# A graph layer on one core: other block widths, a table of places and adds placed by pieces at the start

## The chip, the cores and the metric

One core of a Trainium2 chip. The metric is the device time of one execution in microseconds; smaller is better. The core has TensorE (PE in the profile; PEld its weight loads), VectorE (DVE), ScalarE (ACT), GpSimd (POOL) and SyncE (SP, here the queue that issues the loads), each with an instruction stream of its own that runs in order; semaphores tie them together.

## The reference

With an 8192 x 8192 adjacency matrix and 8192 x 128 features:

```
deg  = sum(adj, axis=0) + 1
dinv = deg ** -0.5
out  = (dinv[:, None] * adj * dinv[None, :]) @ (x @ weight) + x @ self_weight + bias
out  = relu(out) + x
out  = layernorm(out) * gamma + beta
```

All of it is 32-bit float. The matrix is 268 MB, so nearly all traffic is its loading; nearly all arithmetic is adj @ (dinv * x).

## The kernel before, in words

The matrix is cut into **blocks** of columns (WIDTHS: 192, 256, then 22 of 352) and each block into four **chunks** of 2048 rows, numbered n = 0 to 95 through all blocks; odd blocks run through the chunks backwards (chunk_of), so that the last chunk of a block and the first of the next have the same rows. A **group** is 32 columns: 6, 8 or 11 a block.

- **SP** (L204 to L216) loads each chunk in four **pieces** of 512 rows (L214), and ahead of the fourth chunk of a block that block's rows of x (L200, called in L211). A chunk lies at its place in a ring of 78 units of 512 elements (a chunk of g groups takes g units); before a load that reuses a place, SP waits for the products of the last chunk that lay there (OVER, L207). All waits and loads of SP are in one queue, in order.
- **VectorE** (L508 to L516) transposes every piece in place in 32 x 32 squares (turn, L488); for the first EARLY = 3 blocks it also sums the last half chunk of a block by columns (end_sums, L505). After the turn of chunk n it **adds** finished products of an earlier chunk m from PSUM to agg (add: L497 a copy where the rows are fresh, else L499): m + 5 = n for m < 8, else m + 6 (adds_after, L90).
- **ScalarE** (L428, in column_sums) sums the columns of every chunk group by group: 512 elements a sum for the first three chunks, 256 for each half of the fourth; in the first EARLY blocks the second half of the fourth is VectorE's.
- **POOL** (L246 to L294) copies x to the four quarters of the partitions, adds up the column sums to degrees (L249 to L274; the step at L259 needs the last of the sums), raises them to the power -0.5 (L279) and scales x with them (L285), in three parts: groups 0 and 1 first. After block EARLY it issues five loads of constants (L318).
- **TensorE** (products, L353 to L367): for each group four products, one for each quarter of 32 partitions; weights are the scaled x, 32 x 128, the moving side 32 x 512 of the chunk. A product is two instructions. A block's first product waits for its scaled x. Chunks write two PSUM banks in turn, by chunk number odd or even (side_of): before a chunk may write its bank, the add of the chunk that was there before has to be done (L394). The fourth chunk of a block and the first of the next are summed up in the same bank without an add between them.
- The tail, with the last three chunks mixed in, computes the products with weight and self_weight, the relu and the normalisation.

The order on each engine is written out by hand, by these tables alone; there is no planner.

Of the kernel before, what the change touches and what calls it, by code (L numbers as in the profile page):

```python
# [12 lines left out]
SQ = 32  # L13
QUARTERS = P // SQ
BANK = 512
TILES = BANK // SQ
CHUNKS = 4
RING = 156 * 1024 // 4
LANDINGS = 10
PIECES = 4  # L20
PIECE = TILES // PIECES
PARTS = CHUNKS + 1
CUTS = (0, 2, 5)
WIDE = 352
WIDTHS = [192, 256] + [WIDE] * 22
EARLY = 3
FAST = 2
EPS = 1e-5

# [1 line left out]
def gcn_kernel(nc, x, adj, weight, self_weight, bias, gamma, beta, out):  # L31
    N, D = x.shape
    assert D == P and N == CHUNKS * TILES * P and sum(WIDTHS) == N and len(WIDTHS) % 2 == 0
    BLOCKS = len(WIDTHS)
    LAST = BLOCKS - 1
    SEQ = BLOCKS * CHUNKS
    FIRST = [sum(WIDTHS[:k]) for k in range(BLOCKS)]
    GROUPS = [w // SQ for w in WIDTHS]
    MOST = max(GROUPS)
# [20 lines left out]
    def is_added(n):  # L60
        return n < SEQ - CHUNKS and not continues(n + 1)
# [12 lines left out]
        return chunk_of(n) % 2  # L74

    PLACE, OVER = [], []
    cursor = 0
    for n in range(SEQ + CHUNKS):  # L80
        size = TILES * (WIDTHS[n // CHUNKS] if n < SEQ else WIDE)
        if cursor + size > RING:
            cursor = 0
        below = [m for m in range(n) if PLACE[m][0] < cursor + size and cursor < PLACE[m][1]]
        OVER.append(max(below) if below else None)
        PLACE.append((cursor, cursor + size))
        cursor += size

    def adds_after(n):
        return [m for m in range(SEQ - CHUNKS) if is_added(m) and m + (5 if m < 2 * CHUNKS else 6) == n]  # L90

    SUMS = [g * (PARTS - 1 if k < EARLY else PARTS) for k, g in enumerate(GROUPS)]
    SUMS_BEFORE = [sum(SUMS[:k]) for k in range(BLOCKS + 1)]

    with ExitStack() as ctx:
# [29 lines left out]
        def slot(n):  # L125
            return store[:, PLACE[n][0]:PLACE[n][1]]

        def chunk_store(n):
            w = WIDTHS[n // CHUNKS]
            return slot(n)[:, :TILES * w].rearrange("p (t c) -> p t c", t=TILES)  # L130
# [12 lines left out]
        bank = [ctx.enter_context(nc.psum_tensor(f"bank{i}", [P, QUARTERS, BANK], F32)) for i in range(2)]  # L143
# [10 lines left out]
        landed = [[sem(f"landed{i}_{p}") for p in range(PIECES)] for i in range(LANDINGS)]  # L154
        copied = sem("copied")
        x_loaded = [sem(f"x_loaded{i}") for i in range(2)]
        transposed = sem("transposed")
        summed = sem("summed")
        end_summed = sem("end_summed")
# [30 lines left out]
        def visits(n):  # L190
            return n // LANDINGS + 1
# [45 lines left out]
        def _(pool):  # L237
# [6 lines left out]
            def degrees(k):  # L244
                par, n = k % 2, GROUPS[k]
                lo, hi = slice(0, SQ), slice(SQ, 2 * SQ)  # L246
                bottom, top = slice(0, 2 * SQ), slice(2 * SQ, P)
                pool.wait_ge(summed, SUMS_BEFORE[k] + (CHUNKS - 1) * n)
                step(nc.gpsimd.tensor_tensor(first_sum[:, 0, 0:n], partial[:, par, 0, 0:n],  # L249
                                             partial[:, par, 1, 0:n], ALU.add))  # L250
                pool.wait_ge(folding, steps[0])
                step(nc.gpsimd.tensor_tensor(first_sum[:, 1, 0:n], first_sum[:, 0, 0:n],
                                             partial[:, par, 2, 0:n], ALU.add))
                pool.wait_ge(folding, steps[0])
                step(nc.gpsimd.tensor_scalar(first_sum[lo, 1, 0:n], first_sum[lo, 1, 0:n], 1.0, None, ALU.add))
                pool.wait_ge(summed, SUMS_BEFORE[k + 1])
                if k < EARLY:
                    pool.wait_ge(end_summed, k + 1)
                step(nc.gpsimd.tensor_tensor(row_sum[:, 0, 0:n], partial[:, par, 3, 0:n],  # L259
                                             partial[:, par, 4, 0:n], ALU.add))  # L260
                pool.wait_ge(folding, steps[0])
                step(nc.gpsimd.tensor_tensor(row_sum[:, 1, 0:n], row_sum[:, 0, 0:n], first_sum[:, 1, 0:n], ALU.add))
                pool.wait_ge(folding, steps[0])
                step(nc.gpsimd.tensor_copy(upper[bottom, 0:n], row_sum[top, 1, 0:n]))
                pool.wait_ge(folding, steps[0])
                step(nc.gpsimd.tensor_tensor(folded[bottom, 0:n], row_sum[bottom, 1, 0:n], upper[bottom, 0:n], ALU.add))
                pool.wait_ge(folding, steps[0])
                step(nc.gpsimd.tensor_copy(second[lo, 0:n], folded[hi, 0:n]))
                pool.wait_ge(folding, steps[0])
                step(nc.gpsimd.tensor_tensor(degree[lo, 0:n], second[lo, 0:n], folded[lo, 0:n], ALU.add))  # L270
                pool.wait_ge(folding, steps[0])
                step(nc.gpsimd.tensor_copy(degree[hi, 0:n], degree[lo, 0:n]))
                pool.wait_ge(folding, steps[0])
                step(nc.gpsimd.tensor_copy(degree[top, 0:n], degree[bottom, 0:n]))  # L274
                pool.wait_ge(folding, steps[0])
# [35 lines left out]
            for k in range(BLOCKS):  # L311
                copies(k)
                degrees_and_scale(k)
                if k == EARLY:
                    for dst, src in ((w_sb, weight[:, :]), (ws_sb, self_weight[:, :]),
                                     (bias_sb, bias.partition_broadcast(P)), (gamma_sb, gamma.partition_broadcast(P)),
                                     (beta_sb, beta.partition_broadcast(P))):
                        pool.dma_start(dst, src).then_inc(const_loaded, 16)  # L318
# [33 lines left out]
        def _(pe):  # L352
# [16 lines left out]
            def self_and_agg(f):  # L369
# [18 lines left out]
                    mm = nc.tensor.matmul(aggw_ps[u][:, b * D:b * D + D], agg[:, s, rows], w_sb, start=True, stop=True)  # L388
                mm.then_inc(aggw_done, 1)

            for n in range(SEQ - CHUNKS + 1):
                if not continues(n) and n >= 2:
                    m = max(m for m in range(n) if side_of(m) == side_of(n))
                    pe.wait_ge(added, ADDS_BEFORE[m + 1])  # L394
                products(n, range(GROUPS[n // CHUNKS]))

            n, every = SEQ - CHUNKS + 1, GROUPS[LAST]
# [5 lines left out]
            for j in (2, 3):  # L403
                n, f = SEQ - CHUNKS + j, 4 * j - 6
# [13 lines left out]
        def _(act):  # L418
# [14 lines left out]
            for n in range(SEQ):  # L433
                k, i = divmod(n, CHUNKS)
                if i == 0 and k >= 2:
                    act.wait_ge(dinv_ready, 2 * (k - 1))
                if i < CHUNKS - 1:
                    column_sums(n, slice(0, TILES), i, (n + 1) * PIECES)
                else:
                    column_sums(n, slice(0, TILES // 2), i, n * PIECES + PIECES // 2)  # L440
                    if k >= EARLY:
                        column_sums(n, slice(TILES // 2, TILES), i + 1, (n + 1) * PIECES)

            bias_b = bias_sb.unsqueeze(1).to_broadcast([P, OUT_TILES, D])
# [35 lines left out]

        @block.vector
        def _(dve):
            def turn(n):
                w = WIDTHS[n // CHUNKS]
                for p in range(PIECES):
                    dve.wait_ge(landed[n % LANDINGS][p], 16 * visits(n))
                    here = slot(n)[:, p * PIECE * w:(p + 1) * PIECE * w]
                    nc.vector.transpose(here, here).then_inc(transposed, 1)  # L488

            def add(n):  # L490
                s = chunk_of(n)
                dve.wait_ge(multiplied, n + 1)
                if ADDS_BEFORE[n] > 0:
                    dve.wait_ge(added, ADDS_BEFORE[n])
                ps, rows = by_rows(bank[side_of(n)][:, :, :]), agg_rows(s)
                if FRESH[n]:
                    nc.vector.tensor_copy(rows, ps).then_inc(added, 1)  # L497
                else:
                    nc.vector.tensor_tensor(rows, rows, ps, ALU.add).then_inc(added, 1)  # L499

            def end_sums(n):
                k = n // CHUNKS
                dve.wait_ge(transposed, (n + 1) * PIECES)
                halves = chunk_store(n)[:, TILES // 2:, :].rearrange("p t (g r) -> p g t r", r=SQ)
                nc.vector.tensor_reduce(partial[:, k % 2, PARTS - 1, 0:GROUPS[k]], halves,  # L505
                                        AX_XY, ALU.add).then_inc(end_summed, 1)

            for n in range(SEQ):  # L508
                turn(n)
                if n < EARLY * CHUNKS and n % CHUNKS == CHUNKS - 1:  # L510
                    end_sums(n)
                for m in adds_after(n):
                    add(m)
            for n in range(SEQ, SEQ + CHUNKS):
                for m in adds_after(n):
                    add(m)  # L516

            def turn_x(j):
# [113 lines left out]
```

## Time and profile before

| | us |
|---|---|
| three runs: median (lowest to highest) | 993.27 (992.34 to 993.78) |
| the profiled execution | 993.05 |
| its span, first to last instruction | 991.3 |
| granted clock of TensorE, mean over the span | 0.981 |

| engine | busy us | share |
|---|---|---|
| PE | 923.5 | 93% |
| DVE | 831.0 | 84% |
| ACT | 718.9 | 73% |
| POOL | 297.4 | 30% |

The profile is of one execution. Times in its views count from the start of the span. "Idle before <-X" names what ended an engine's wait. In merged rows of a timeline, "x4" is the number of instructions that the row puts together, and its second number the time they take together. The clock of TensorE is shown as a share of 2.4 GHz: 1.00 or 0.50.

### The profile page before, as it was taken

The page shows a single profiled execution, that of the slowest core. Times are in us where ns is not written, and L with a number is a line of the kernel's source. Part 1 is how long each engine was busy: PE and PEld are TensorE (multiplying, and loading weights), DVE is VectorE, ACT ScalarE, POOL GpSimd, SP SyncE. Part 2 cuts the span into 40 slices and gives each one's busy share as a digit, 9 for nine tenths or more (in the row PEclk, how much of TensorE's full clock was granted, in tenths as well). Part 3 has the DMA queues.
Part 4 walks back from the last instruction along what each step waited for, and adds up shares of the span by engine and source line. Part 5 has one row for each costly group of instructions (what it writes and reads, how often), then busy time and mean ns, then how long its engine had stood idle before and what let it go on. Part 6 is the DMA issues. An engine that isn't in the chain of part 4 may idle for free.

```text
span 991.3 us, 21515 instructions
## 1 busy us (share of the span) xinstructions
PE 923.5 (93%) x8448; PEld 434.0 (44%) x8448; DVE 831.0 (84%) x720; ACT 718.9 (73%) x2607; POOL 297.4 (30%) x490
## 2 busy tenths in 40 slices
PE   0888999999999999999999999999999999999971
PEld 0333444444444444444444444444444444445560
DVE  6999969889789888789888789888789888856687
ACT  5666968977868868868777877877877777741564
POOL 1233143133133133124124123223222232230676
PEclk9988999999999999999999999999999999999986
DMA  9999799988999889988889899899889998997122
GB/s 295 345 384 394 253 315 314 331 303 296 334 294 318 319 294 333 311 297 327 305 307 324 302 320 307 300 330 306 307 318 298 322 316 294 325 211 156 33 60 79
DMA packets 255174, 286.95 MB, mean 289 GB/s; under 512 B 39952, under 2 KB 252944, under 8 KB 255072
## 3 DMA queue, kind: packets, MB, share of 16 engines
q1 hardware_dynamic: 254912, 285.24, 85.6%
q8 instruction: 66, 1.08, 0.4%
q0 software_dynamic: 160, 0.33, 0.2%
q14 instruction: 36, 0.29, 0.1%
HBM read 281.35 MB, written 4.19 MB: 288 GB/s over the span
## 4 chain that ended last, share of the span: by engine, by line
PE 86%; DVE 8%; SPq 1%; issue 1%; ACT 1%; POOL 1%; DMA 1%; DVEq 0%; ACTq 0%; POOLq 0%
PE bank L362 85%; DVE store L488 3%; SPq L214 1%; DVE store L557 1%; DVE agg L497 1%; ACT store L465 1%; PE bank L379 1%; DMA store<-in_adj_dram 1%; DVE agg L530 1%; PE bank L388 1%; DVE shift L548 1%; DVE partial L505 0%; ACT store L457 0%; DVE mean_var L537 0%; DVE store L606 0%
## 5 line engine op out<-in xcount | busy, mean ns | idle before, releaser
L362 PE MATMUL bank<-store,xs 32*128 32x512 f32 x8192 | 889.6, 592 | 40.1 <-POOL xs L285 37.8
L428 ACT ACTIVATE junk<-store 128x512 bf16<-128x512 f32 (+1 forms) x1255 | 665.9, 532 | 202.5 <-DVE store L488 119.2
L488 DVE STREAM_TRANSPOSE store<-store 128x1408 f32<-128x1408 f32 (+2 forms) x384 | 601.3, 1587 | 121.5 <-DMA store<-in_adj_dram 114.3
L362 PEld LDWEIGHTS bank<-store,xs 32*128 32x128 f32 x8192 | 401.7, 186 | 520.8 <-issue 476.4
L428 ACT ACTIVATION_READ_ACCUMULATOR junk<-store 128x1 f32 x1255 | 235.1, 187 | 0.0
L499 DVE TENSOR_TENSOR agg<-agg,bank 128x2048 f32<-128x2048 f32 x65 | 146.3, 2250 | 2.5 <-PE bank L362 2.5
L293 POOL COPY xs<-xs 32x1408 f32<-32x1408 f32 (+2 forms) x24 | 31.5, 1313 | 331.9 <-DMA xs<-in_x_dram 331.9
L285 POOL TENSOR_TENSOR xs<-xs,dinv 128x256 f32<-128x256 f32 (+3 forms) x72 | 67.1, 946 | 3.8
L279 POOL TENSOR_TENSOR dinv<-degree,minus_half 128x2 f32<-128x2 f32 (+3 forms) x48 | 59.0, 1230 | 1.9
L259 POOL TENSOR_TENSOR row_sum<-partial 128x11 f32<-128x11 f32 (+2 forms) x24 | 5.0, 207 | 180.0 <-ACT junk L428 171.0
L465 ACT ACTIVATE store<-store,shift,rstd 128x128 f32<-128x128 f32 x64 | 26.4, 482 | 26.4 <-DVE shift L548 26.4
L249 POOL TENSOR_TENSOR first_sum<-partial 128x11 f32<-128x11 f32 (+2 forms) x24 | 5.0, 210 | 105.2 <-ACT junk L428 105.2
L295 POOL COPY xs<-xs 64x1408 f32<-64x1408 f32 (+2 forms) x24 | 31.6, 1318 | 1.5
L557 DVE SCALAR_TENSOR_TENSOR store<-bank,dinv_out,store 128x128 f32<-128x128 f32 x64 | 18.0, 344 | 16.6 <-PE bank L388 12.5
L334 POOL TENSOR_TENSOR rstd<-var_eps,minus_half 128x4 f32<-128x4 f32 x16 | 16.2, 1015 | 47.0 <-DVE var_eps L543 47.0
L451 ACT ACTIVATE bank<-bias_sb 128x512 f32<-128x512 f32 x16 | 9.5, 601 | 22.2 <-DVE agg L530 21.7
L379 PE MATMUL bank<-ws_sb,store 128*128 128x128 f32 x128 | 19.6, 300 | 6.3 <-ACT bank L451 6.3
L379 PEld LDWEIGHTS bank<-ws_sb,store 128*128 128x128 f32 x128 | 16.6, 202 | 14.7 <-issue 9.7
L457 ACT ACTIVATE store<-bank 128x512 f32<-128x512 f32 x16 | 9.4, 585 | 15.7 <-PE bank L379 15.7
L388 PE MATMUL bank<-w_sb,agg 128*128 128x128 f32 x128 | 18.4, 291 | 0.1
L343 POOL TENSOR_TENSOR store<-store,beta_sb 128x512 f32<-128x512 f32 x14 | 18.1, 1295 | 1.1
L339 POOL TENSOR_TENSOR store<-store,gamma_sb 128x512 f32<-128x512 f32 x14 | 17.7, 1265 | 0.0
(33 smaller groups left out, 146.9 us busy)
## 6 DMA issues: line engine op xcount, KB each, us to landing
store<-in_adj_dram SPq DMA_DIRECT2D x352, 704.0 KB, 7.1
store<-in_adj_dram SPq DMA_DIRECT2D x16, 512.0 KB, 8.9
store<-in_adj_dram SPq DMA_DIRECT2D x16, 384.0 KB, 7.2
store<-in_x_dram SPq DMA_DIRECT2D x16, 256.0 KB, 4.8
out_dram<-store SPq DMA_DIRECT2D x16, 256.0 KB, 2.3
xs<-in_x_dram SPq DMA_DIRECT2D x22, 176.0 KB, 2.7
xs<-in_x_dram SPq DMA_DIRECT2D x1, 128.0 KB, 8.8
xs<-in_x_dram SPq DMA_DIRECT2D x1, 96.0 KB, 6.9
```

Source lines behind the costliest of these rows:

```text
L279: nc.gpsimd.tensor_tensor(dinv[:, g0 + a:g0 + b], degree[:, a:b], minus_half[:, a:b], ALU.pow).then_inc(dinv_ready, 1)
L285: nc.gpsimd.tensor_tensor(xs[:, par, a:b, :], xs[:, par, a:b, :], d, ALU.mult).then_inc(scaled, 1)
L293: nc.gpsimd.tensor_copy(xs[SQ:2 * SQ, par, 0:n, :], xs[0:SQ, par, 0:n, :]).then_inc(copied, 1)
L295: nc.gpsimd.tensor_copy(xs[2 * SQ:P, par, 0:n, :], xs[0:2 * SQ, par, 0:n, :]).then_inc(copied, 1)
L362: mm = nc.tensor.matmul(to[:, q, :], xs[strip, k % 2, g, :], tiles[strip, :, SQ * g:SQ * g + SQ], start=g == 0 and not continues(n), stop= ...
L379: mm = nc.tensor.matmul(self_ps[u][:, b * D:b * D + D], x_t[j][:, rows], ws_sb, start=False, stop=True, skip_group_check=True)
L388: mm = nc.tensor.matmul(aggw_ps[u][:, b * D:b * D + D], agg[:, s, rows], w_sb, start=True, stop=True)
L428: nc.scalar.activation(junk[:, count[0] % 2, 0:size].rearrange("p (t r) -> p t r", r=SQ), chunk_store(n)[:, tiles, SQ * g:SQ * g + SQ], AC ...
L465: last = nc.scalar.activation(res[u][:, b, :], pre[u][:, b, :], ACT.Identity, scale=rstd[u][:, b:b + 1], bias=shift[u][:, b:b + 1])
L488: nc.vector.transpose(here, here).then_inc(transposed, 1)
L499: nc.vector.tensor_tensor(rows, rows, ps, ALU.add).then_inc(added, 1)
L557: last = nc.vector.scalar_tensor_tensor(pre[u][:, b, :], aggw_ps[f % 2][:, b * D:b * D + D], dinv_out[:, tile:tile + 1], pre[u][:, b, :], ...
```

## The change

Five things change together.

1. The first blocks are 224, 288 and 288 wide (7, 9 and 9 groups); 21 blocks of 352 follow. There are 1024 groups of products in all, as before.
2. The places of chunks 0 to 13 come from a table, the later ones go round seven places of 11 units. By this, loads wait for these products (chunk <- chunk): 9 <- 1, 10 <- 3, 11 <- 4, 12 <- 5, then n <- n - 7. Before: 8 and 9 without a wait, 10 <- 1, 11 <- 3, then n <- n - 7.
3. VectorE sums the last half chunk of blocks 0, 1 and 3 in place of 0, 1 and 2; ScalarE does block 2's.
4. An add is placed after a piece, not after a chunk: add m after piece 3 of chunk m + 6, but add 0 after piece 3 of chunk 5, add 1 after piece 2 of chunk 7, add 9 after piece 1 of chunk 15, and add 13 after piece 3 of chunk 18. Before, adds 0 to 6 came after chunk m + 5.
5. Ahead of its first real products, and once 23 column sums are done (chunks 0 to 2 and two groups of chunk 3), TensorE runs twenty products on chunk 0's data into bank 0. The first real product of the bank overwrites what they leave.

The constants are loaded after block 4 instead of block 3. The diff, cut to its core:

```diff
-WIDTHS = [192, 256] + [WIDE] * 22
-EARLY = 3
+WIDTHS = [224, 288, 288] + [WIDE] * 21
+END_SUMS = (0, 1, 3)
+FIRST_PLACES = (0, 7, 14, 21, 28, 37, 47, 57, 68, 3, 13, 23, 33, 44)
+PLACES, PHASE = 7, 5
+LATER = (6, 3)
+SOONER = {0: (5, 3), 1: (6, 2), 9: (6, 1), 13: (5, 3)}
+WARM = 5
+WARM_AFTER = 2
...
     for n in range(SEQ + CHUNKS):
-        size = TILES * (WIDTHS[n // CHUNKS] if n < SEQ else WIDE)
-        if cursor + size > RING:
-            cursor = 0
...
+        wide = WIDTHS[n // CHUNKS] // SQ if n < SEQ else MOST
+        g = FIRST_PLACES[n] if n < len(FIRST_PLACES) else (n - len(FIRST_PLACES) + PHASE) % PLACES * MOST
+        a, b = (v * TILES * SQ for v in (g, g + wide))
...
-    def adds_after(n):
-        return [m for m in range(SEQ - CHUNKS) if is_added(m) and m + (5 if m < 2 * CHUNKS else 6) == n]
+    def adds_after(n, p):
+        return [m for m in range(SEQ - CHUNKS) if is_added(m)
+                and (m + SOONER.get(m, LATER)[0], SOONER.get(m, LATER)[1]) == (n, p)]
...
-                if k == EARLY:
+                if k == CHUNKS:
                     for dst, src in ((w_sb, weight[:, :]), (ws_sb, self_weight[:, :]),
...
+            pe.wait_ge(summed, SUMS_BEFORE[0] + (CHUNKS - 1) * GROUPS[0] + WARM_AFTER)
+            for i in range(WARM):
+                for q in range(QUARTERS):
+                    strip = slice(SQ * q, SQ * q + SQ)
+                    nc.tensor.matmul(bank[0][:, q, :], chunk_store(0)[strip, 0, 0:D], chunk_store(0)[strip, :, 0:SQ],
+                                     start=True, stop=True, skip_group_check=True)
...
-                    if k >= EARLY:
+                    if k not in END_SUMS:
                         column_sums(n, slice(TILES // 2, TILES), i + 1, (n + 1) * PIECES)
...
             for n in range(SEQ):
-                turn(n)
-                if n < EARLY * CHUNKS and n % CHUNKS == CHUNKS - 1:
-                    end_sums(n)
-                for m in adds_after(n):
-                    add(m)
+                for p in range(PIECES):
+                    turn(n, p)
+                    if p == PIECES - 1 and n % CHUNKS == CHUNKS - 1 and n // CHUNKS in END_SUMS:
+                        end_sums(n)
+                    for m in adds_after(n, p):
+                        add(m)
```

## Rows read from the trace of the kernel before

**Rows 1.** The page: busy time, share of the span and instructions of TensorE.

```profile
PE 923.5 (93%) x8448; PEld 434.0 (44%) x8448; DVE 831.0 (84%) x720; ACT 718.9 (73%) x2607; POOL 297.4 (30%) x490
```

**Rows 2.** The chain of waits from 91 us on: start us, us, what.

```profile
91.35 811.18 PE bank L362 x7536
```

**Rows 3.** Waits of TensorE, whole span: us in total, times, longest us.

```profile
PE bank L362 <- POOL xs L285: 37.8, 3, 29.6
```

**Rows 4.** Timeline of TensorE from 0 to 90: start us, us.

```profile
29.59 23.39 PE L362 MATMUL bank<-store,xs 32*128 32x512 f32 x192 [29.59 <-POOL xs L285]
57.15 30.13 PE L362 MATMUL bank<-store,xs 32*128 32x512 f32 x256 [4.17 <-POOL xs L285]
```

**Rows 5.** Stretches of 2 us: length, PE busy (x), granted clock, DMA share, GB/s.

```profile
52.00:54.00 2.00, 0.98 (x12) 1.00 1.06 398
54.00:56.00 2.00, 0.00 (x0) 0.79 1.06 397
60.00:62.00 2.00, 2.00 (x16) 0.50 1.06 395
62.00:64.00 2.00, 2.00 (x24) 1.00 1.07 395
```

**Rows 6.** Timeline of VectorE from 0 to 130: start us, us.

```profile
4.43 0.98 DVE L488 STREAM_TRANSPOSE store<-store 128x768 f32<-128x768 f32 x1 [4.43 <-DMA store<-in_adj_dram]
...
16.48 0.98 DVE L488 STREAM_TRANSPOSE store<-store 128x768 f32<-128x768 f32 x1 [0.23 <-DMA store<-in_adj_dram]
18.19 0.98 DVE L488 STREAM_TRANSPOSE store<-store 128x768 f32<-128x768 f32 x1 [0.72 <-DMA store<-in_adj_dram]
...
23.13 0.98 DVE L488 STREAM_TRANSPOSE store<-store 128x768 f32<-128x768 f32 x1 [0.21 <-DMA store<-in_adj_dram]
24.15 1.75 DVE L505 TENSOR_REDUCE partial<-store 128x6 f32<-128x1536 f32 x1
...
35.27 1.25 DVE L488 STREAM_TRANSPOSE store<-store 128x1024 f32<-128x1024 f32 x1 [0.27 <-DMA store<-in_adj_dram]
...
44.36 2.25 DVE L497 COPY agg<-bank 128x2048 f32<-128x2048 f32 x1
46.53 4.60 DVE L488 STREAM_TRANSPOSE store<-store 128x1024 f32<-128x1024 f32 x4
51.17 2.29 DVE L505 TENSOR_REDUCE partial<-store 128x8 f32<-128x2048 f32 x1
...
84.53 3.09 DVE L505 TENSOR_REDUCE partial<-store 128x11 f32<-128x2816 f32 x1
...
89.73 18.43 DVE L488 STREAM_TRANSPOSE store<-store 128x1408 f32<-128x1408 f32 x12
```

**Rows 7.** GB/s in 40 slices of 0 to 60; the issue at 39.24 and its us to landing.

```profile
GB/s 0 113 355 346 327 328 326 325 326 327 327 266 320 327 330 346 348 348 349 349 346 350 348 348 350 348 344 229 347 350 350 364 395 399 396 400 397 399 395 401
...
39.24 1.42 SPq L214 DMA_DIRECT2D store<-in_adj_dram  x1
...
store<-in_adj_dram SPq DMA_DIRECT2D x1, 512.0 KB, 10.2
```

**Rows 8.** Timeline of ScalarE, block 0: a sum of 512 elements, one of 256.

```profile
21.66 0.61 ACT L428 ACTIVATE junk<-store 128x512 bf16<-128x512 f32 x1
...
23.29 0.40 ACT L428 ACTIVATE junk<-store 128x256 bf16<-128x256 f32 x1
```

**Rows 9.** Timelines of POOL and VectorE from 128 to 160: first constant, longest wait.

```profile
132.78 0.79 POOL L318 DMA_DIRECT2D w_sb<-in_L_gnn_weight_dram  x1
...
143.46 1.65 DVE L488 STREAM_TRANSPOSE store<-store 128x1408 f32<-128x1408 f32 x1 [2.78 <-DMA store<-in_adj_dram]
```

**Rows 10.** SP's longest wait; a held load's issue and its us to landing.

```profile
SPq L200 <- PE bank L362: 145.9, 21, 11.1
...
122.38 0.37 SPq L214 DMA_DIRECT2D store<-in_adj_dram  x1
...
store<-in_adj_dram SPq DMA_DIRECT2D x1, 704.0 KB, 4.7
```

More of the change, by code:

```diff
@@ L78, in gcn_kernel @@
     PLACE, OVER = [], []
-    cursor = 0
     for n in range(SEQ + CHUNKS):
-        size = TILES * (WIDTHS[n // CHUNKS] if n < SEQ else WIDE)
-        if cursor + size > RING:
-            cursor = 0
-        below = [m for m in range(n) if PLACE[m][0] < cursor + size and cursor < PLACE[m][1]]
-        OVER.append(max(below) if below else None)
-        PLACE.append((cursor, cursor + size))
-        cursor += size
-    def adds_after(n):
-        return [m for m in range(SEQ - CHUNKS) if is_added(m) and m + (5 if m < 2 * CHUNKS else 6) == n]
-    SUMS = [g * (PARTS - 1 if k < EARLY else PARTS) for k, g in enumerate(GROUPS)]
+        wide = WIDTHS[n // CHUNKS] // SQ if n < SEQ else MOST
+        g = FIRST_PLACES[n] if n < len(FIRST_PLACES) else (n - len(FIRST_PLACES) + PHASE) % PLACES * MOST
+        a, b = (v * TILES * SQ for v in (g, g + wide))
+        assert b <= RING
+        below = [m for m in range(n) if PLACE[m][0] < b and a < PLACE[m][1]]
+        OVER.append(max(below) if below else None)
+        PLACE.append((a, b))
+    def adds_after(n, p):
+        return [m for m in range(SEQ - CHUNKS) if is_added(m)
+                and (m + SOONER.get(m, LATER)[0], SOONER.get(m, LATER)[1]) == (n, p)]
+    SUMS = [g * (PARTS - 1 if k in END_SUMS else PARTS) for k, g in enumerate(GROUPS)]
     SUMS_BEFORE = [sum(SUMS[:k]) for k in range(BLOCKS + 1)]
@@ L256, in degrees @@
                 pool.wait_ge(summed, SUMS_BEFORE[k + 1])
-                if k < EARLY:
-                    pool.wait_ge(end_summed, k + 1)
+                if k in END_SUMS:
+                    pool.wait_ge(end_summed, END_SUMS.index(k) + 1)
                 step(nc.gpsimd.tensor_tensor(row_sum[:, 0, 0:n], partial[:, par, 3, 0:n],
@@ L482, in _, with turn @@
         def _(dve):
-            def turn(n):
+            def turn(n, p):
                 w = WIDTHS[n // CHUNKS]
[L485 to L488, printed above, removed]
+                dve.wait_ge(landed[n % LANDINGS][p], 16 * visits(n))
+                here = slot(n)[:, p * PIECE * w:(p + 1) * PIECE * w]
+                nc.vector.transpose(here, here).then_inc(transposed, 1)
             def add(n):
@@ L508, in _ @@
             for n in range(SEQ):
-                turn(n)
-                if n < EARLY * CHUNKS and n % CHUNKS == CHUNKS - 1:
-                    end_sums(n)
-                for m in adds_after(n):
-                    add(m)
-            for n in range(SEQ, SEQ + CHUNKS):
-                for m in adds_after(n):
+                for p in range(PIECES):
[4 more added lines that the diff above has]
+                        add(m)
+            for n in range(SEQ, SEQ + LATER[0]):
+                for m in adds_after(n, LATER[1]):
                     add(m)
```

## The prediction

> **What bounds the kernel now.** I read the page first. TensorE is busy for 93% of the span [rows 1], and in the chain of waits one unbroken piece of products, L362, lasts from 91.35 to 902.5 us: 811.18 us, 7536 matmuls [rows 2]. Eight matmuls are one group (four quarters, two instructions each), so a group takes 811.18 / 942 = 0.861 us, or 0.858 without the 2.7 us of a slow start told of below. There are 1024 groups whatever the widths are. Behind 91.35 there is nothing to win, except by stalling it; all that the change can give lies ahead of it.
>
> TensorE's waits put 37.8 us on three waits for the scaled x, the longest 29.6 [rows 3]. Its timeline shows them as 29.59 us before the first product, 4.17 between block 0 and block 1, and from 87.28 to 91.35, 4.07 [rows 4]. Each restart is slow as well: block 0's 24 groups take 23.39 us where 24 x 0.858 is 20.6, and block 1's 32 take 30.13 where 27.5 would do, so a restart costs about 2.7 us [rows 4]. The windows say why: in the wait after block 0 the granted clock falls to 0.50, the 1.2 GHz level, and is back at 1.00 (2.4 GHz) some 5 us after the products resume [rows 5]. The waits of 4.17 and 4.07 were long enough for that.
>
> Who is late? At 23.13 the last piece of block 0 is turned, a reduce of 1.75 us follows, and the first product starts 3.68 us after that ends [rows 4, 6]; the 3.68 is POOL's chain and is the same for every block. At block 1 the last reduce ends at 53.46 and the product starts at 57.15, again 3.69. So each start is: last piece landed, turned, reduced, then 3.7 us.
>
> **The change, part by part.** *Widths.* Block 0 has 7 groups for 6, block 1 nine for 8, block 2 nine for 11: more products to cover the next block's loading, but more bytes ahead of them. A piece of 768-byte rows lands every 12.05 / 10 = 1.205 us [rows 6]; the bandwidth row gives 327, 348 and 398 GB/s for rows of 768, 1024 and 1408 bytes [rows 7], which is 1.205, 1.505 and 1.81 us a piece. Rows of 896 and 1152 bytes do not occur. Between their neighbours lie 1.355 and 1.607, which I take. Bounds for 1152 bytes: 1.48 (the 398 GB/s already) and 1.655 (the slope from 768 to 1024 continued); for 896: 1.317 and 1.407 (at 348 and at 326 GB/s).
>
> Block 0 then ends landing 16 x 0.15 = 2.4 us later, with 0.1 for the larger x read: 25.6 instead of 23.1. Before, block 1's last piece landed at 39.24 + 10.2 = 49.4 [rows 7], that is 26.3 us after block 0's, 16 x 1.505 = 24.1 and 2.3 for its x read (the dip to 229 GB/s) and whatever else held it. After: 16 x 1.607 + 2.4 = 28.1, so the last piece of chunk 7 lands at 53.7 and the third at 52.1. The 2.3 may be as little as 1.0, since block 0's x read cost about 0.6 (the dip to 266 GB/s in a slice of 1.5 us is 0.3, its own 96 KB 0.3).
>
> *x ready for block 0:* 29.59 + 2.5, plus 0.13 for a wider transpose (0.98 at 768, 1.25 at 1024 columns) and 0.27 for a wider reduce (the reduces of 1536 and 2048 elements took 1.75 and 2.29 [rows 6]): 32.5.
>
> *Twenty products ahead.* They wait for 23 column sums. Chunk 2's last piece was turned at 19.17 [rows 6]; 12 pieces later by 0.15, and wider, it is 21.1; seven sums of 0.61 and two of 0.40 [rows 8] make it 26.2. Twenty products are five groups: 4.3 us, and 2.7 for the slow start, so they end at 33.2. The first real product starts there, at full clock, 0.7 us after x is ready. Chunks 0 to 2 take 3 x 7 x 0.858 = 18.0: they end at 51.2.
>
> *Adds placed by pieces.* This decides it. Chunk 3 writes the bank of chunk 1, so it waits for add 1 (L497). Before, that copy came after chunk 6, at 44.36 [rows 6], before TensorE needed it. Now it stands behind piece 2 of chunk 7, and VectorE's queue is in order: that piece lands at 52.1, is turned by 53.5 (1.38 us, between 1.25 and 1.65 [rows 6, 9]), and the copy takes 2.25. Chunk 3 starts at **55.8**, after a wait of 4.6 us, longer than both waits that lowered the clock. At the low clock it ends at 55.8 + 6.0 + 2.7 = 64.5.
> Queued behind the copy are piece 3 and the reduce: turned by 56.9, reduced (2304 elements, 2.56 us between 2.29 and 3.09 [rows 6]) by 59.5, scaled x at 63.1. That is before 64.5, so block 1 follows chunk 3 without a gap: the wait for x has moved ahead of chunk 3, and the slow start is mostly hidden by it.
>
> *Block 2's fourth sums go to ScalarE*, and its pieces are narrower. VectorE has no wait from 53.5 on: chunk 8, add 2 and chunk 9 by 71.9 (1.28 us a piece, between 4.60 / 4 and 18.43 / 12 [rows 6]). ScalarE then has 18 sums of 0.61 and 18 of 0.40, 18.3 us, and POOL 3.6: ready at 93.8. TensorE finishes block 1 at 64.5 + 36 x 0.858 = 95.4. Slack 1.6, cost nothing, and one for one beyond that.
> *Block 4:* from the end of chunk 13's products come add 13 (2.2), two transposes (3.1), 22 sums of 0.40 (8.8) and 3.7, together 17.8, against two chunks, 22 x 0.858 = 18.9. Slack 1.1.
> *The constants' five loads* move one block on. In the kernel before, POOL issued them at 132.8 and a piece then kept VectorE waiting 2.78 us [rows 9]. Block 4 with a slack of 1.1 could not hide that; block 5 has more, since its adds stay as they were. Cost nothing.
> *The table of places* lets SP's loads of chunks 10 and 11 start after chunks 3 and 4 (before: 1 and 3). A held load landed 4.7 us after its issue [rows 10]; chunk 4 ends at 72.2, so chunk 11 starts landing at about 77.6, and VectorE comes to it at 79.2. Slack 1.6, cost nothing.
>
> **Sum.** From chunk 3's first group to block 2's first there are 7 + 28 = 35 groups, 30.0 us. The kernel before starts its group 56 at 91.35 with a slow start still to come. The changed one has its only slow start inside the 35, and stands at group 56 at 55.8 + 30.0 = 85.8 apart from it. The slow starts cancel: 91.35 - 85.8 = **5.5 us** saved. The rest, tail included, is as before. The profiled execution took 993.05 us (span 991.3, the rest around it), the median of the three runs is 993.27: 993.05 - 5.5 = **987.5**. The twenty products are worth nothing here: without them chunk 2 would end at 32.5 + 2.7 + 18.0 = 53.2, still ahead of 55.8.
>
> **A rule against these rows.** The rows show 327, 348 and 398 GB/s as rows widen from 768 to 1408 bytes [rows 7]; as a mechanism, if 896 and 1152 bytes already moved at 398, pieces would take 1.153 and 1.482 us, piece 2 of chunk 7 would land 3.2 + 1.9 = 5.1 us sooner, and chunk 3 would wait 2.0 us from 48.7, with no fall of the clock, then block 1 until 58.0. The end: 58.0 + 24.0 (28 groups) against 91.35 + 2.7: 12.0 saved, 981.0. The Trainium skill, DMA: Bandwidth & Descriptors, Specifications, says that a transfer reaches line rate from 512 bytes on, which would make widths indifferent. The 327 GB/s of 768-byte rows speak against it, so this case gets 0.04.
>
> **Rivals.** (a) *The clock stays up* over the 4.6 us, and x at 63.1 is the bound: 1.4 less, 986.1. Against it: both waits of that size lowered it. 0.12. (b) *The thin slacks don't hold:* ScalarE brings block 2 or block 4 late by 1 to 3.5 us; 988.5 to 991.0. For it: both rest on interpolated or back-to-back times. 0.15. (c) *SP's in-order wait.* Chunk 10's loads, and all behind them, now wait for chunk 3, which itself waits for a landing. If held loads come more than 3.2 us later than I have them (both slacks of 1.6), TensorE idles before block 2, and the clock falls again (2.7). At 8.5 us late the end is 987.5 + 5.3 + 2.7 = 995.5, slower than before. SP's longest wait for products was 11.1 us [rows 10], but no row shows such a delay after its release. 0.06. (d) *Nothing changes:* the longer loading eats the whole gain, as it would if x and its neighbours held block 1 for 8 us instead of 2.4. 993. 0.05.
>
> **Numbers.** My own case has 0.58: 987.5, by the bounds above 983.7 (15 pieces at 1.48, 16 at 1.317, 1.0 for 2.3: 1.9 + 0.6 + 1.3) to 989.3 (0.7 + 0.8, and 0.3 for the transpose). The range 983.5 to 991.0 holds that, (a) and (b). A measurement of this kernel can tell about 0.2%, 2 us, from no change. Faster by more than that: my case, (a), the rule and most of (b), 0.86. Same 0.08, slower 0.06.
>
> **What would show it.** Right: TensorE's largest wait after the first is ended by L497's copy, near 51 to 56; granted clock 0.50 after it; no wait for x at blocks 1 and 2. Wrong: a wait for x at block 1 (clock stayed, or landing sooner), any wait of over 1 us at block 2 or 4, or a third piece of chunk 7 turned far from 52.

## The result, and the profile after

The changed kernel takes 985.31 us (median of 4 runs, 985.15 to 985.62) against 992.81 for the kernel before on the same chip: ratio 0.9924, 95% interval 0.9907 to 0.9941, or 7.5 us faster. That is inside the range given (983.5 to 991.0), on the side forecast, and 2.2 us below the number itself. The profiled execution took 985.29 us, its span is 983.4; the profiled one of before took 993.05, so the two traces to be compared differ by 7.8 us.

TensorE's timeline of the changed kernel up to 170 us (start us, us; the counterpart of [rows 4]):

```profile
24.27 6.27 PE L406 MATMUL bank<-store 32*128 32x512 f32 x40 [24.27 <-ACT junk L446]
30.37 18.30 PE L371 MATMUL bank<-store,xs 32*128 32x512 f32 x168
51.74 9.62 PE L371 MATMUL bank<-store,xs 32*128 32x512 f32 x72 [3.07 <-DVE agg L514]
61.61 44.92 PE L371 MATMUL bank<-store,xs 32*128 32x512 f32 x416 [0.25 <-POOL xs L294]
107.28 17.45 PE L371 MATMUL bank<-store,xs 32*128 32x512 f32 x160 [0.76 <-DVE agg L516]
125.07 45.30 PE L371 MATMUL bank<-store,xs 32*128 32x512 f32 x416 [0.34 <-POOL xs L294]
```

L406 is the twenty products, L371 the real ones. Before, there were three starts, each after a wait for x: the two of [rows 4] and this one, from the same view:

```profile
91.35 39.11 PE L362 MATMUL bank<-store,xs 32*128 32x512 f32 x340 [4.07 <-POOL xs L285]
```

They have become one start and one larger wait, 3.07 us, ended by the copy of add 1 (L514), ahead of chunk 3. Block 1 follows chunk 3 with hardly a gap: its second part of x makes it wait 0.25 us. VectorE's timeline around the wait (the counterpart of [rows 6]), and POOL's last step for block 1's first x:

```profile
45.12 4.39 DVE L505 STREAM_TRANSPOSE store<-store 128x1152 f32<-128x1152 f32 x3 [0.77 <-DMA store<-in_adj_dram]
49.43 2.25 DVE L514 COPY agg<-bank 128x2048 f32<-128x2048 f32 x1
51.61 1.36 DVE L505 STREAM_TRANSPOSE store<-store 128x1152 f32<-128x1152 f32 x1
53.00 2.55 DVE L522 TENSOR_REDUCE partial<-store 128x9 f32<-128x2304 f32 x1
...
58.60 0.61 POOL L294 TENSOR_TENSOR xs<-xs,dinv 128x256 f32<-128x256 f32 x1
```

The third piece of chunk 7 is turned at 49.5, the copy ends at 51.7, TensorE resumes at 51.74; the fourth piece and the reduce stand in the queue behind the copy. Block 1's first x is ready at 59.2 and first used at 59.5. The clock in this wait, in stretches of 2 us (columns of [rows 5]):

```profile
48.00:50.00 2.00, 0.67 (x8) 1.00 1.08 389
50.00:52.00 2.00, 0.26 (x4) 0.91 1.08 389
52.00:54.00 2.00, 2.00 (x12) 0.50 1.09 392
54.00:56.00 2.00, 2.00 (x16) 0.74 1.09 390
```

It falls to 0.50 as products resume and is back near 55, sooner than the 5 us or so that followed a restart before. And the loading, GB/s in 40 slices of 0 to 60 (the counterpart of [rows 7]):

```profile
GB/s 0 139 376 379 379 379 379 379 378 379 381 340 362 379 379 392 389 389 391 392 384 389 391 392 388 377 389 297 362 389 390 392 388 391 390 392 397 370 388 275
```

Rows of 896 bytes move at 379 GB/s, where 768 moved at 327; rows of 1152 at 390, where 1024 moved at 348. A piece is 458,752 bytes / 379 = 1.21 us and 589,824 / 390 = 1.51 us: the times of the narrower pieces before, 1.205 and 1.505. The wider pieces landed in no more time.

**Where the time went.** Against 0.858 us a group, these times are lost. The first real product starts at 30.4 (before at 29.6). Ahead of chunk 3 it is 3.3 us (21.37 us between the starts, where 21 groups are 18.02), and 2.1 in the next nine groups (9.87 against 7.72: the slow start and the wait for x). The next two stretches lose 1.1 and 0.6, block 4 loses 0.4. Together that is 37.9 us. Before, 45.8 were lost: 29.6, then 7.0 and 6.7 by the same sums, then 2.5 in the slow start at 91.35. The difference is 7.9; the two profiled executions differ by 7.8.

### The profile page after: what moved, and what is told of

Same layout as the page of the kernel before. It is cut to its first block, busy times and chain, and to the rows that moved or that the text cites. A ratio compares the mean times of both kernels' runs of the same rounds, so it can differ in the third digit from the quotient of the medians.

```text
span 983.4 us, 21591 instructions
## 1 busy us (share of the span) xinstructions
PE 924.4 (94%) x8488; PEld 453.1 (46%) x8488; DVE 831.2 (85%) x720; ACT 718.2 (73%) x2603; POOL 297.4 (30%) x490
## 4 chain that ended last, share of the span: by engine, by line
PE 83%; DVE 7%; SPq 4%; POOL 2%; DMA 2%; issue 1%; ACT 1%; DVEq 0%; ACTq 0%; POOLq 0%
PE bank L371 81%; SPq L223 4%; DMA store<-in_adj_dram 2%; DVE store L505 2%; DVE store L575 1%; ACT store L483 1%; PE bank L388 1%; POOL dinv L288 1%; DVE agg L548 1%; DVE agg L516 1%; PE bank L397 1%; DVE shift L566 1%; DVE partial L522 1%; POOL xs L294 0%; ACT store L475 0%
## 5 line engine op out<-in xcount | busy, mean ns | idle before, releaser
L371 PE MATMUL bank<-store,xs 32*128 32x512 f32 x8192 | 884.8, 589 | 6.8 <-DVE agg L514 3.1
L371 PEld LDWEIGHTS bank<-store,xs 32*128 32x128 f32 x8192 | 418.9, 185 | 466.3 <-issue 451.2
L406 PE MATMUL bank<-store 32*128 32x512 f32 x40 | 6.3, 781 | 24.3 <-ACT junk L446 24.3
L397 PE MATMUL bank<-w_sb,agg 128*128 128x128 f32 x128 | 18.3, 290 | 0.1
```

Of the source, the lines that this page charges most:

```text
L371: mm = nc.tensor.matmul(to[:, q, :], xs[strip, k % 2, g, :], tiles[strip, :, SQ * g:SQ * g + SQ], start=g == 0 and not continues(n), stop= ...
```

## The experiments

Each edit is made to the changed kernel, if nothing else is said. All were timed against the kernel before on the same chip, whose medians were 992.6 to 992.8.

**The twenty products taken away** (`WARM = 0`). They compute nothing that the output uses.

> The changed kernel without the twenty products. Theory A (the wait for add 1 decides, the products ahead are worth nothing): chunk 0 starts cold at about 30.0, chunk 2 ends at about 50.7 instead of 48.7, the wait ahead of chunk 3 shrinks from 3.1 to about 1.1 us, the clock stays at 1.00, chunk 3 starts at 51.7 as before and block 1's third group at 61.6; time within 0.5 us of the changed kernel (985.3). Theory B (the slow start that they take away is gained): 2 to 2.7 us slower, 987.3 to 988.

985.46 us (5 runs; ratio 0.9927, 0.9913 to 0.9940): no change. Its TensorE:

```profile
30.32 20.02 PE L371 MATMUL bank<-store,xs 32*128 32x512 f32 x168 [30.32 <-POOL xs L294]
51.99 6.29 PE L371 MATMUL bank<-store,xs 32*128 32x512 f32 x56 [1.65 <-DVE agg L514]
59.54 2.00 PE L371 MATMUL bank<-store,xs 32*128 32x512 f32 x16 [1.25 <-POOL xs L294]
61.88 44.91 PE L371 MATMUL bank<-store,xs 32*128 32x512 f32 x416 [0.35 <-POOL xs L294]
```

Chunks 0 to 2 take 20.0 instead of 18.3 us, the wait ahead of chunk 3 is shorter (1.65), and block 1's third group starts at 61.9, with the products at 61.6. Theory A holds, but for a wait of 1.25 us for block 1's x that it did not have.

**The same products put into the kernel before** (the lines of the diff, with `WARM = 5`).

> The kernel before with the twenty products ahead, nothing else. Theory A (block 1's x decides): block 0 ends 2 to 3 us sooner, the wait for block 1's x grows by the same, block 1 still starts at 57.1: no change, within 0.7 us of before. Theory B (the slow start is gained): 2 to 2.7 us faster.

992.59 us (11 runs; 0.9999, 0.9990 to 1.0008): no change, as theory A had it.

```profile
30.78 20.82 PE L364 MATMUL bank<-store,xs 32*128 32x512 f32 x192
56.66 29.43 PE L364 MATMUL bank<-store,xs 32*128 32x512 f32 x256 [5.05 <-POOL xs L287]
```

Block 0 is 2.6 us shorter than in [rows 4]; block 1's start moves by only 0.5, and the wait for its x grows from 4.17 to 5.05.

**Add 1 three pieces sooner, after the last piece of chunk 6** (`1: (5, 3)` in SOONER), first with the products ahead, then without them.

> Add 1 back behind the last piece of chunk 6; the twenty products stay. Theory A (a wait has to come, and ahead of chunk 3 its slow start is hidden): chunk 3 starts at 48.7 without a wait, TensorE then waits about 2.5 us for block 1's x at about 57.2, and if the clock falls in it, the slow start is paid after it: 984.4 to 986.2, a gain of at most 1 us. Theory B (add 1 in front of the last piece only delays block 1): the whole 2.0 us that the last piece is turned sooner are gained, 983.3.

984.84 us (984.17 to 985.32; 0.9922, 0.9910 to 0.9935): inside theory A's band, and not told apart from the changed kernel. Theory B's 2.0 us are not there. With add 1 in its new place, VectorE turns all four pieces of chunk 7 behind it, and block 1's x is ready only 0.7 us sooner (58.5 against 59.2).

```profile
58.59 2.00 PE L371 MATMUL bank<-store,xs 32*128 32x512 f32 x16 [2.96 <-POOL xs L294]
```

After this wait of 2.96 us the clock was still at 1.00 (stretches of 2 us):

```profile
56.00:58.00 2.00, 0.00 (x0) 1.00 1.09 390
58.00:60.00 2.00, 1.41 (x15) 1.00 1.09 392
```

> Both together: no products ahead, add 1 behind the last piece of chunk 6. Theory A: chunk 0 starts cold at 30.0, chunk 3 ends at about 56.7, block 1's x comes at about 57.2, the wait is too short for the clock to fall, and 2.0 us are gained on the changed kernel: 983.3. Theory B (the products ahead are worth their slow start): slower than the kernel with add 1 early alone.

986.03 us (984.29 to 987.44; 0.9934, 0.9922 to 0.9947): a miss for theory A's 983.3. It is slower than with the products ahead, as theory B had it, but the two intervals overlap. Chunk 0 ends later without the products ahead, and VectorE's queue stands still 2.17 us for it at add 0:

```profile
39.09 2.29 DVE L514 COPY agg<-bank 128x2048 f32<-128x2048 f32 x1 [2.17 <-PE bank L371]
```

Block 1 starts at 60.00, after a wait of 2.95 us in which this time the clock did fall:

```profile
58.00:60.00 2.00, 0.00 (x1) 0.86 1.10 347
60.00:62.00 2.00, 2.00 (x12) 0.50 1.06 364
```

**Widths 224, 256, 320** (`WIDTHS = [224, 256, 320] + ...`).

> Blocks of 224, 256 and 320 in place of 224, 288 and 288. Theory S (a row of a load costs the same within steps of 256 bytes: 768 and 896 alike, 1024 and 1152 alike, 1280 like 1408): pieces of 1024-byte rows land every 1.505 us like those of 1152, so block 1's last piece lands at 49.6 as in the changed kernel; pieces of 1280-byte rows land every 1.81 us. Theory L (cost grows evenly between the steps that the kernel before showed, and 896 and 1152 were cheap by their place): 1280-byte rows every 1.66 to 1.71 us. Time by S: block 1 ends 3.4 us sooner on TensorE while block 2 is not ready sooner: 2 to 5 us slower than the changed kernel.

989.12 us (0.9965, 0.9953 to 0.9978), 3.8 slower than the change. Its GB/s in 40 slices of 0 to 60, and VectorE at chunk 7:

```profile
GB/s 0 119 378 379 379 378 381 380 376 381 379 334 352 378 380 363 348 348 348 349 351 349 349 348 352 350 345 251 333 350 348 351 364 360 366 361 369 359 364 364
...
47.99 1.25 DVE L505 STREAM_TRANSPOSE store<-store 128x1024 f32<-128x1024 f32 x1 [0.25 <-DMA store<-in_adj_dram]
```

The rates are 379 for 896 bytes, 348 for 1024 and 364 for 1280: a 1280-byte piece is 655,360 / 364 = 1.80 us, the time of 1408 bytes. That is theory S. The third piece of chunk 7 lands at 48.0 here and at 48.1 in the changed kernel (whose three turns end at 49.5, the last taking 1.38), so block 1's 288 columns cost no more landing time than 256. The time lies in the forecast band, but the largest of the added waits of TensorE is for an add within block 1, not for block 2's x:

```profile
76.05 15.41 PE L371 MATMUL bank<-store,xs 32*128 32x512 f32 x128 [2.86 <-DVE agg L514]
```

**Constants back after block 3** (`if k == 3`).

> The changed kernel with the five loads of constants back after block 3. Theory A (they collide with the loads of chunks 18 and 19, and block 4, which has no slack, pays): TensorE waits 1 to 4 us more ahead of block 4, 986.3 to 989.3, more if the clock falls in that wait. Theory B (VectorE waits for chunk 13's products there anyway and hides them): 985.3 within 0.5.

985.57 us (0.9929, 0.9916 to 0.9943): no change, theory B. VectorE waits for chunk 13's products (second row) by 1.20 us here, and by the same 1.20 us in the changed kernel:

```profile
139.75 2.25 DVE L516 TENSOR_TENSOR agg<-agg,bank 128x2048 f32<-128x2048 f32 x1
143.20 2.29 DVE L516 TENSOR_TENSOR agg<-agg,bank 128x2048 f32<-128x2048 f32 x1 [1.20 <-PE bank L371]
```

**Blocks and places alone** (no products ahead, `SOONER = {m: (5, 3) for m in range(8)}`, `END_SUMS = (0, 1, 2)`, constants after block 3), and **each of the two schedules alone put back**: the adds (`SOONER` as here) and the sums (`END_SUMS = (0, 1, 2)`).

> Only the widths and the table of places: no products ahead, adds after whole chunks as before (m + 5 for m under 8, then m + 6), the early sums of blocks 0, 1 and 2, constants after block 3. Theory A (the blocks carry the gain, by rows of 896 and 1152 bytes that land as fast as those of 768 and 1024): 985.5 to 988, what is lost against the changed kernel lying ahead of blocks 3 and 4. Theory B (the placed adds and sums carry it): over 990.

> The changed kernel with its adds after whole chunks as before (m + 5 for m under 8, then m + 6); widths, places, early sums, products ahead and constants as changed. Theory A (VectorE's queue waits for products at adds 2, 4 and 5, as in the run of blocks and places alone, and add 9 stands behind the whole of chunk 15): 1 to 4 us slower than the changed kernel, 986.3 to 989.3, shown as waits of VectorE for TensorE at 70 to 80 us and waits of TensorE at chunk 10. Theory B (only the early sums matter): 985.3 within 0.7.

> The changed kernel with the early sums of blocks 0, 1 and 2 instead of 0, 1 and 3. Theory A (block 3's fourth sums on ScalarE come 3 us later than VectorE's): TensorE waits about 3 us ahead of block 3, and the clock may fall there: 987.5 to 991. Theory B (block 2 ready sooner makes up for it): 985.3 within 0.7.

The three take 990.40 us (10 runs, 989.06 to 993.6; 0.9982, 0.9970 to 0.9994), 987.67 (0.9951, 0.9937 to 0.9964) and 988.64 (0.9962, 0.9950 to 0.9975). Blocks and places alone give 2.3 of the 7.5 us, so the theory that they carry the gain missed, though five of the ten runs lie below 990 (widths and places were not tried one without the other). Adds as before cost 2.3 and sums as before 3.2 us against the changed kernel on the same chip (985.41, below), both within their theory A; 2.3, 2.3 and 3.2 together are 7.8, near the whole. TensorE in the first of the three, whose profiled execution was a long one, 993.30:

```profile
60.11 49.61 PE L371 MATMUL bank<-store,xs 32*128 32x512 f32 x432 [2.93 <-POOL xs L294]
111.61 8.01 PE L371 MATMUL bank<-store,xs 32*128 32x512 f32 x72 [1.88 <-DVE agg L516]
119.91 8.01 PE L371 MATMUL bank<-store,xs 32*128 32x512 f32 x72 [0.30 <-DVE agg L516]
130.03 20.52 PE L371 MATMUL bank<-store,xs 32*128 32x512 f32 x172 [2.10 <-POOL xs L294]
```

The waits come back: for block 1's x at 60, for an add at 111 and for block 3's x at 130. VectorE's queue, in the same kernel, around adds 4 and 5:

```profile
71.18 2.29 DVE L514 COPY agg<-bank 128x2048 f32<-128x2048 f32 x1 [2.47 <-PE bank L371]
73.39 5.14 DVE L505 STREAM_TRANSPOSE store<-store 128x1152 f32<-128x1152 f32 x4
78.90 2.29 DVE L516 TENSOR_TENSOR agg<-agg,bank 128x2048 f32<-128x2048 f32 x1 [0.37 <-PE bank L371]
```

An add placed too soon stands still in front of transposes whose data is there: chunk 10's last piece had landed at 67.72, and the copy in front of its transposes waited for products until 71.18. With the adds alone as before it is the same, and the price comes later, at an add:

```profile
67.47 2.29 DVE L514 COPY agg<-bank 128x2048 f32<-128x2048 f32 x1 [1.19 <-PE bank L371]
...
57.70 32.88 PE L371 MATMUL bank<-store,xs 32*128 32x512 f32 x288 [3.10 <-POOL xs L294]
117.55 52.64 PE L371 MATMUL bank<-store,xs 32*128 32x512 f32 x488 [2.16 <-DVE agg L516]
```

Block 1 starts at 57.70 there, before the 59.5 of the changed kernel. So by these traces the 2.3 us of the adds are not earned at chunk 3, where the prediction looked, but by the later adds. With the sums as before, block 2's reduce delays an add instead (VectorE at 80.6, TensorE at 85.4), and block 3's x waits for ScalarE, by 1.39 and 0.66 us, less than the 3 expected:

```profile
80.59 2.55 DVE L522 TENSOR_REDUCE partial<-store 128x9 f32<-128x2304 f32 x1
83.06 2.28 DVE L516 TENSOR_TENSOR agg<-agg,bank 128x2048 f32<-128x2048 f32 x1
...
85.39 39.06 PE L371 MATMUL bank<-store,xs 32*128 32x512 f32 x360 [1.99 <-DVE agg L516]
125.84 2.00 PE L371 MATMUL bank<-store,xs 32*128 32x512 f32 x16 [1.39 <-POOL xs L294]
128.50 41.85 PE L371 MATMUL bank<-store,xs 32*128 32x512 f32 x384 [0.66 <-POOL xs L294]
```

**A first part of three groups** (`CUTS = (0, 3, 6)`), then the same without the products ahead, beside the changed kernel once more.

> The changed kernel with x scaled in parts of 3, 3 and the rest instead of 2, 3 and the rest. Theory A (the second part comes 2.4 to 2.7 us after the first, and two groups cover only 1.7: blocks 1, 3 and 4 lose 0.5, 0.6 and 0.4 us at their third group): these three waits go, a wait of at most 0.4 ahead of a block's first group may come, 984.0 to 984.8. Theory B (the first part is 0.4 later and every block start pays it): 985.3 to 986.5.

> x scaled in parts of 3, 3 and the rest, and no products ahead. Theory A (the products ahead are worth nothing, and without them the wait ahead of chunk 3 is 1 to 2 us, too short for the clock to fall): 983.3 to 984.5, as with them. Theory B (they are worth their slow start once the third-group waits are gone): 985.5 or more.

> The changed kernel once more, beside the others on the same chip: 985.3 within 0.7. By the theory that a wait of 3.1 us ahead of chunk 3 lowers the clock in some executions and not in others, its times spread over about 1.7 us.

The times are 984.07 us (983.33 to 984.31; 0.9916, 0.9900 to 0.9931), 983.53 (4 runs, 983.32 to 983.70; 0.9908, 0.9894 to 0.9921), and for the changed kernel again 985.41 (5 runs, 985.11 to 985.74; its spread is 0.6, not the 1.7 that I expected). The last two ran on the same chip and do not overlap: the version with three groups and no products ahead is 1.9 us faster than the change, the lowest median of all. Its TensorE waits twice after the start, and then no more up to 170 us:

```profile
30.52 20.10 PE L371 MATMUL bank<-store,xs 32*128 32x512 f32 x168 [30.52 <-POOL xs L294]
52.03 6.29 PE L371 MATMUL bank<-store,xs 32*128 32x512 f32 x56 [1.41 <-DVE agg L514]
59.93 110.61 PE L371 MATMUL bank<-store,xs 32*128 32x512 f32 x1028 [1.60 <-POOL xs L294]
```

With the products ahead the second wait is 1.61 us, where at most 0.4 was expected; the waits at the third groups are gone as theory A had it.

## Why the prediction was right, and where it was off

*The deciding wait* was where it was put: chunk 3, for add 1, behind the third piece of chunk 7. The forecast's 55.8 for the start of chunk 3 was 51.74, its wait of 4.6 us was 3.07, and the clock fell as forecast. Block 1's x came before TensorE needed it, by 0.3 us where the forecast had 1.4, but for its second part. By the prediction's own signs this is its case, with two marks against it: a small wait for x in block 1, and a third piece of chunk 7 that was turned at 49.5, where the sum has 53.5.

*The term mis-sized* is the landing of a piece. I interpolated 1.355 and 1.607 us for rows of 896 and 1152 bytes; they took 1.21 and 1.51. That is 16 x 0.145 and 15 x 0.1, 3.8 of the 4.1 us. 1.21 lies outside my bounds (1.317 to 1.407), 1.51 inside. The case with both at 398 GB/s was nearer in landing (1.153 and 1.482), but not in its time, 981.0: the rows take longer than that, the clock did fall, and small waits came. The Trainium skill, DMA: Bandwidth & Descriptors, Specifications, has line rate from 512 bytes on; the bandwidth rows here disagree: 327 to 398 GB/s for rows of 768 to 1408 bytes, with 896 faster than 1024.

*The slow start* at chunk 3 was put at 2.7. The nine groups from there lost 2.1; by the starts of single products the wait for x cost 0.4 of that, and the slow start 1.7. The slow start at 91.35 of before, against which the forecast set it, cost 2.5. So the two did not cancel: 0.7 better.

*The slacks did not all hold.* Rival (b) came in small: 0.76 us for an add ahead of chunk 10, 0.25 and 0.34 for the second part of x in blocks 1 and 3; by the starts of groups some 2.5 us with block 4. What I had not priced is that a block's x comes in parts: the products of the first two groups cover 1.7 us, and the second part comes 2.4 to 2.7 after the first. The runs with a first part of three groups show it: these waits go.

So 5.5 became 5.5 + 4.1 + 0.7 - 2.5, which is 7.8 against 7.8 measured between the profiles. That the time came within 2.2 us of the number is in part luck: the gain from landing and the small waits are errors of opposite sign, and the larger alone would have put the time at 983.4, just outside the range.

*The twenty products* were forecast to be worth nothing, and are, in both kernels. *The constants* cost nothing at their new place as forecast, but my reason for moving them was wrong: in the changed kernel they cost nothing at the old one either. *Block 2's sums* on ScalarE cost nothing, as forecast; that their move, with block 3's to VectorE, is worth 3.2 us I had not priced. *SP's held loads* (c) of chunks 10 and 11 made TensorE wait nowhere. The wait ahead of chunk 10 goes back to a load: its add stands behind the last piece of chunk 14, for which VectorE waited 1.32 us.

```profile
103.41 1.65 DVE L505 STREAM_TRANSPOSE store<-store 128x1408 f32<-128x1408 f32 x1 [1.32 <-DMA store<-in_adj_dram]
104.98 2.25 DVE L516 TENSOR_TENSOR agg<-agg,bank 128x2048 f32<-128x2048 f32 x1
```

That piece landed 3.0 us after the one before it, while block 3's x was being read (issued at 98.86, landed at 104.42). That the reading of x held it up is not shown.

## What to carry to other kernels

Find the one wait that sets the end of the start-up and price every part of a change against it: the products ahead took 1.7 us off the first three chunks (2.6 off block 0 in the kernel before) and gave nothing, because what ended the wait behind them hardly depended on them. On an engine with one queue, an operation placed too soon can cost time as well as one placed too late: it stands in front of work that is ready. And before widening or narrowing loads, time the row lengths themselves instead of interpolating.

## What the runs showed of the hardware

The time of a load's row went in steps here. Per piece of 512 rows, 768 and 896 bytes took 1.205 and 1.21 us, 1024 and 1152 bytes 1.505 and 1.51, 1280 and 1408 bytes 1.80 and 1.81. Six lengths fit steps of 256 bytes of some 0.3 us; lengths between them were not tried.

The length of a wait did not tell by itself whether TensorE's clock fell. In the profiled executions of the changed kernel and its variants, ten waits lasted 2.60 to 3.11 us. The granted clock was 0.50 after nine of them, the shortest one (2.60, with the sums as before) among them, and 1.00 after one of 2.96. Of three waits of 2.06 to 2.16 us one (2.10, blocks and places alone) was followed by 0.50. After the waits of 2.60 and 2.10 (stretches of 2 us; products resume at 51.79 and 130.03):

```profile
52.00:54.00 2.00, 2.00 (x16) 0.70 1.08 389
54.00:56.00 2.00, 2.00 (x12) 0.50 1.10 392
...
130.00:132.00 2.00, 1.98 (x16) 0.75 0.98 344
132.00:134.00 2.00, 2.00 (x15) 0.50 1.07 399
```

The kernel with blocks and places alone ran from 989.06 to 993.6, and the one with add 1 sooner and no products ahead from 984.29 to 987.44. That a clock which falls in some executions and not in others makes such spreads is likely but not shown: of each only one execution was profiled.
